# Graph-attention kernel: set-up of x reordered, tile 0's transposes at a lag of 11 slots, range flags by a TensorE transpose, row sums by a constant column

## The edit

- The set-up: x's f16 parts of the first two quarters are made ahead of the pairs, the high and low halves of `xparts` change places, the splits of `xT` and `xwT` are put in other slots, and the first half of `adj` of tile 1 gets its own load.
- Tile 0's transposes, high and low parts and mix run at a lag of 11 slots, not 13; the other tiles keep theirs.
- `xparts` gets a column that holds the constant 16, and the two mix matmuls take it with them (257 and 129 columns, not 256 and 128); the exp no longer writes an accumulator, and the reciprocal reads the sum from PSUM when the mix is done.
- The range flag takes the maximum over f32 `x` rather than over `xT_hi`, in pairs 0 and 1 rather than behind the last pair, and the maximum over partitions goes by a TensorE transpose and a VectorE reduce, not by a GpSimd all-reduce.

```diff
-        xparts = sb("xparts", [P, TILES, 2 * D], f16)
+        xparts = sb("xparts", [P, TILES, 2 * D + 2], f16)
...
+        def back_t(j, r, lag):
+
+            off, u = back(r, lag - 2)
+            i = 2 * j + off
+            if first(i) and exists(i):
+                return off, u
+            off, u = back(r, lag)
+            i = 2 * j + off
+            return (off, u) if not (first(i) and exists(i)) else (-2 * TILES, u)
...
-        X_HIGH_AT = (11, 13)
-        X_LOW_AT = (11, 12, 14, 15)
+        X_HIGH_AT = (13, 15)
+        X_LOW_AT = (14, 15)
+        X_RANGE_AT = (3, 9, 13)
+
+        FLAGS_AT = (4, 5, 6, 10, 11)
...
+                    sp.dma_start(adj[:, 0, 0:N // 2], adj_tiles[:, 0, 0:N // 2]).then_inc(adj_begun[0], 16)
             sp.dma_start(adj[:, 0, N // 2:N], adj_tiles[:, 0, N // 2:N]).then_inc(adj_loaded[0], 16)
-            sp.dma_start(adj[:, 1, :], adj_tiles[:, 1, :]).then_inc(adj_loaded[1], 16)
...
+            nc.gpsimd.memset(xparts[:, :, 2 * D:2 * D + 1], X_SCALE).then_inc(ones_ready, 1)
...
-            pool.wait_ge(flag_local, 1)
-            nc.gpsimd.partition_all_reduce(flag_max[:, :], flag_row[:, :], P,
-                                           bass.bass_isa.ReduceOp.max).then_inc(flag_step_pool, 1)
-            pool.wait_ge(flag_step_pool, 1)
-            nc.gpsimd.tensor_scalar(flag_word[:, :], flag_max[:, :], 1.0, None, ALU.is_gt).then_inc(flag_ready, 1)
...
-                off, g = back(r, T_LAG)
+                off, g = back_t(j, r, T_LAG)
                 i = 2 * j + off
                 if not exists(i):
                     return
-                if g == 0 and first(i):
-                    pe.wait_ge(xT_split, QUARTERS)
-                    pe.wait_ge(xwT_kept, QUARTERS - 1)
+                if first(i) and g in (0, 2):
+                    pe.wait_ge(xT_split, 3 + g // 2)
+                    pe.wait_ge(xwT_kept, 2 + g // 2)
...
-                    nc.tensor.matmul(mixed_ps[:, 0:2 * D], hi, xparts[:, m, :], start=(m == 0), stop=False,
-                                     skip_group_check=True)
-                    last = nc.tensor.matmul(mixed_ps[:, 0:D], lo, xparts[:, m, 0:D], start=False,
+                    nc.tensor.matmul(mixed_ps[:, 0:2 * D + 1], hi, xparts[:, m, 0:2 * D + 1], start=(m == 0),
+                                     stop=False, skip_group_check=True)
+                    last = nc.tensor.matmul(mixed_ps[:, D:2 * D + 1], lo, xparts[:, m, D:2 * D + 1], start=False,
...
-                    if isinstance(j, int) and j == 0 and r == 3:
-                        make_xT(2)
-                        make_xT(3)
+                    if isinstance(j, int) and j == 0 and r in (1, 3):
+                        make_xT(2 + r // 2)
                     transposes(j, r)
+                    if isinstance(j, int) and j == PAIRS and r == 8:
+                        pe.wait_ge(flag_cleared, 1)
+                        pe.wait_ge(flag_local, 1)
+                        nc.tensor.transpose(score_ps[:, 0, 0:P], flag_wide[:, :], ident[:, :]).then_inc(flag_turned, 1)
...
-                nc.scalar.activation(xparts[:, rows, 0:D], x[:, rows, :], ACT.Copy, scale=X_SCALE)\
+                nc.scalar.activation(xparts[:, rows, D:2 * D], x[:, rows, :], ACT.Copy, scale=X_SCALE)\
...
+            x_high(1)
+            xwT_high(0)
             xT_high(1)
-            xwT_high(0)
             keep_xwT(1)
-            x_high(1)
...
-                nc.scalar.activation(part, part, ACT.Exp, bias=shift[:, s:s + 1], scale=1.0 / SCORE_SCALE,
-                                     accum_out=part_sum[:, s, c:c + 1]).then_inc(probs_ready, 1)
+                nc.scalar.activation(part, part, ACT.Exp, bias=shift[:, s:s + 1],
+                                     scale=1.0 / SCORE_SCALE).then_inc(probs_ready, 1)
...
-                    if isinstance(j, int) and j == 0 and r in (5, 7):
-                        keep_xwT(r // 2)
+                    if isinstance(j, int) and j == 0 and r == 9:
+                        keep_xwT(2)
+                        keep_xwT(3)
...
-                    if isinstance(j, int) and j == 0 and r == 3:
-                        xT_high(2)
-                        xT_high(3)
+                    if isinstance(j, int) and j == 0 and r in (3, 5):
+                        xT_high(2 + r // 4)
...
+            def do_x_low(c):
+
+                rows = slice(TILES // QUARTERS * c, TILES // QUARTERS * (c + 1))
+                dve.wait_ge(xparts_hi, c + 1)
+                nc.vector.scalar_tensor_tensor(out=xparts[:, rows, 0:D], in0=x[:, rows, :], scalar=X_SCALE,
+                                               in1=xparts[:, rows, D:2 * D], op0=ALU.mult, op1=ALU.subtract)\
+                    .then_inc(xparts_ready, 1)
+
+            def do_range_flag(c):
+                dve.wait_ge(x_loaded[c], 16)
+                rows = slice(TILES // QUARTERS * c, TILES // QUARTERS * (c + 1))
+                nc.vector.tensor_reduce(flag_parts[:, c:c + 1], x[:, rows, :].rearrange("p a d -> p (a d)"), AX.X, ALU.max,
+                                        apply_absolute_value=True).then_inc(flag_step, 1)
+
+            do_range_flag(0)
+            do_x_low(0)
             dve.wait_ge(xwT_hi_begun, 1)
             split_xT(0)
             nc.vector.scalar_tensor_tensor(out=xwT_lo[:, 0:P], in0=set_up_ps(0)[:, 0:P], scalar=w_scaled[:, :],
                                            in1=xwT_hi[:, 0:P], op0=ALU.mult, op1=ALU.subtract)\
                 .then_inc(xwT_begun, 1)
-
+            dve.wait_ge(b_loaded, 16)
+            nc.vector.tensor_scalar(kink_bias[:, :], b_all[:, 0:1], -KINK * SLOPE, None,
+                                    ALU.mult).then_inc(bias_ready, 1)
+            nc.vector.tensor_scalar(relu_bias[:, :], b_all[:, 0:1], KINK * SLOPE * SCORE_SCALE, None,
+                                    ALU.mult).then_inc(bias_ready, 1)
+            do_x_low(1)
+            split_xwT(0)
             split_xT(1)
...
-                off, g = back(r, LO_LAG)
+                off, g = back_t(j, r, LO_LAG)
...
-                off, u = back(r, (T_LAG + 6, T_LAG + 7, MIX_LAG + 8, MIX_LAG + 8, MIX_LAG + 9, MIX_LAG + 10,
-                                   OFFSET_LAG)[step])
+                off, u = back(r, (MIX_LAG + 8, MIX_LAG + 8, MIX_LAG + 8, MIX_LAG + 9, MIX_LAG + 10, OFFSET_LAG)[step])
                 i = 2 * j + off
                 if u or not exists(i):
                     return
                 s = off % 2
                 if step == 0:
-                    dve.wait_ge(probs_ready, QUARTERS * i + QUARTERS)
-                    nc.vector.tensor_scalar(scaled_sum[:, s, :], part_sum[:, s, :], X_SCALE * PROB_SCALE, TINY_SUM,
-                                            ALU.mult, ALU.add, accum_out=row_sum[:, s:s + 1]).then_inc(sum_ready, 1)
+                    dve.wait_ge(mixed, UNITS * i + UNITS)
+                    nc.vector.reciprocal(inv_sum[:, s:s + 1], mixed_ps[:, 2 * D:2 * D + 1]).then_inc(inv_ready, 1)
                 elif step == 1:
-                    dve.wait_ge(sum_ready, i + 1)
-                    nc.vector.reciprocal(inv_sum[:, s:s + 1], row_sum[:, s:s + 1]).then_inc(inv_ready, 1)
-                elif step == 2:
                     dve.wait_ge(inv_ready, i + 1)
-                    dve.wait_ge(mixed, UNITS * i + UNITS)
-                    nc.vector.scalar_tensor_tensor(out=y_hi[:, s, :], in0=mixed_ps[:, 0:D],
+                    nc.vector.scalar_tensor_tensor(out=y_hi[:, s, :], in0=mixed_ps[:, D:2 * D],
...
+            def do_flags(step):
+
+                n = QUARTERS + 5
+                if step == 0:
+                    dve.wait_ge(max_kept, TILES)
+                    nc.vector.tensor_reduce(flag_score[:, :], row_max[:, :], AX.X, ALU.max,
+                                            apply_absolute_value=True).then_inc(flag_step, 1)
+                elif step == 1:
+                    dve.wait_ge(flag_step, n + 1)
+                    nc.vector.tensor_scalar(flag_both[:, :], flag_score[:, :], 1.0 / FLAG_SCORE, flag_range[:, :],
+                                            ALU.mult, ALU.max).then_inc(flag_step, 1)
+                elif step == 2:
+                    dve.wait_ge(flag_cleared, 1)
+                    dve.wait_ge(flag_step, n + 2)
+                    nc.vector.tensor_scalar(flag_wide[:, 0:1], flag_both[:, :], 2.0, None,
+                                            ALU.min).then_inc(flag_local, 1)
+                elif step == 3:
+                    dve.wait_ge(flag_turned, 1)
+                    nc.vector.tensor_reduce(flag_max[:, :], score_ps[:, 0, 0:P], AX.X, ALU.max).then_inc(flag_found, 1)
+                else:
+                    dve.wait_ge(flag_found, 1)
+                    nc.vector.tensor_scalar(flag_word[:, :], flag_max[:, :], 1.0, None,
+                                            ALU.is_gt).then_inc(flag_ready, 1)
...
+                    do_tail(j, r, 0)
+                    do_low(j, r)
```

(128 more changed lines are left out.)

9 lines of the change are left out of this document (2 added, 7 removed).

## What the kernel has to compute

```python
def _L0_gnn_ref(hidden, adj, W, b):
    hw = hidden[None, :, :] * W[:, None, :]
    e = jnp.einsum('knd,md->knm', hw, hidden) + b[:, None, None]
    e = jax.nn.leaky_relu(e, negative_slope=0.2)
    alpha = jnp.where(adj == 1, e[0], neg)       # neg = -9e15
    ...                                          # 2, 3, 4 take e[1], e[2], e[3]
    alpha = jax.nn.softmax(alpha, axis=-1)
    return alpha @ hidden
x = _layernorm(x + _L0_gnn_ref(x, adj, L0_gnn_W, L0_gnn_b), axis=-1)
```

## Where the time went without the edit

| what | value |
|---|---|
| time of the profiled execution | 507.87 us |
| its span | 506.0 us |
| busy of the span: PE, ACT, DVE, POOL | 464.2, 452.9, 423.4, 393.7 us |
| busy from 300 to 329 us: PE, ACT, DVE, POOL | 28.70, 27.86, 24.73, 24.50 of 29 us |
| busy from 24 to 36 us: PE, ACT, DVE, POOL | 5.45, 8.73, 9.96, 12.00 of 12 us |
| busy from 480 to 506 us: PE, ACT, DVE, POOL | 10.88, 8.17, 11.61, 2.25 of 26 us |
| start of the output activation (`normed`) of two successive tiles | 301.22 and 315.72 us |

### Profiler output for the unedited kernel

How to read it: one execution, slowest core, us unless ns; L and a number is a source line. 1 busy time by engine, 2 the same in 40 slices (tenths; PEclk the granted TensorE clock), 3 DMA queues, 4 the chain that set the end, 5 groups by cost and what they waited for, 6 DMA issues and landing times.

```text
span 506.0 us, 13189 instructions
## 1 busy us (share of the span) xinstructions
PE 464.2 (92%) x3882; PEld 357.3 (71%) x3882; DVE 423.4 (84%) x923; ACT 452.9 (90%) x690; POOL 393.7 (78%) x329
## 2 busy tenths in 40 slices
PE   5847989999999999999999999999999999999780
PEld 4325767777777777777777777777777777777570
DVE  1889998988888888988888888998888888898880
ACT  3877989999999999999999999999999999999850
POOL 0697987888889888888889888888889888887501
PEclk9979999999999999999999999999999999999995
DMA  7933344443334444443333444443333444400000
GB/s 230 381 132 122 133 173 168 173 153 111 123 145 157 171 171 166 171 157 113 123 141 155 171 171 166 171 164 114 119 137 154 171 171 166 171 5 5 5 8 12
DMA packets 14207, 71.49 MB, mean 141 GB/s; under 512 B 1776, under 2 KB 9968, under 8 KB 9968
## 3 DMA queue, kind: packets, MB, share of 16 engines
q1 hardware_dynamic: 13520, 71.31, 39.0%
q10 hardware_dynamic: 672, 0.00, 0.1%
HBM read 69.21 MB, written 2.10 MB: 141 GB/s over the span
## 4 chain that ended last, share of the span: by engine, by line
issue 47%; POOL 36%; PE 6%; DVE 3%; SPq 2%; DMA 2%; POOLq 2%; ACT 0%; DVEq 0%
POOL mask L307 19%; POOL probs L313 14%; DMA adj<-in_adj 2%; PE work_ps L481 2%; PE work_ps L456 2%; POOL var_eps L318 1%; SPq L256 1%; SPq L253 1%; POOL row_max L336 1%; PE work_ps L483 1%; POOL rstd L321 1%; PE score_ps L417 1%; DVE flag_parts L845 1%; PE score_ps L418 1%; PE score_ps L419 1%
## 5 line engine op out<-in xcount | busy, mean ns | idle before, releaser
L313 POOL TENSOR_TENSOR probs<-probs,relu 128x1024 f32<-128x1024 f32 x96 | 229.1, 2387 | 60.4 <-ACT relu L599 57.6
L481 PE MATMUL work_ps<-xparts,probT_hi 128*128 128x256 f16 x1024 | 193.1, 273 | 5.6 <-DVE probT_lo L744 4.7
L744 DVE SCALAR_TENSOR_TENSOR probT_lo<-work_ps,probT_hi 128x512 f16<-128x512 f32 x256 | 174.7, 683 | 14.7 <-ACT probT_hi L628 9.0
L483 PE MATMUL work_ps<-xparts,probT_lo 128*128 128x128 f16 x1024 | 181.1, 219 | 0.0
L628 ACT ACTIVATE probT_hi<-work_ps 128x512 f16<-128x512 f32 x256 | 151.8, 593 | 16.1 <-PE work_ps L456 7.1
L456 PEld LDWEIGHTS work_ps<-ident,probs 128*128 128x128 f32 x1024 | 127.1, 141 | 52.3 <-issue 4.0
L456 PE MATMUL work_ps<-ident,probs 128*128 128x128 f32 x1024 | 154.0, 273 | 3.7 <-DVE probT_lo L744 2.1
L599 ACT ACTIVATE relu<-probs,relu_bias 128x1024 f32<-128x1024 f32 x128 | 146.4, 1144 | 6.7 <-POOL probs L313 3.7
L307 POOL TENSOR_SCALAR mask<-adj 128x1024 bf16<-128x1024 int32 x128 | 137.4, 1074 | 17.2 <-DMA adj<-in_adj 14.8
L617 ACT ACTIVATE probs<-probs,shift 128x1024 f32<-128x1024 f32 x128 | 146.2, 1142 | 0.1
L764 DVE CUSTOM_DVE_ANT_0 probs<-score_ps,mask,chunk_max 128x1024 f32<-128x1024 f32 x96 | 122.1, 1272 | 0.3 <-DVE chunk_max L764 0.3
(11 more groups left out here) (59 smaller groups left out, 229.6 us busy)
## 6 DMA issues: line engine op xcount, KB each, us to landing
adj<-in_adj SPq DMA_DIRECT2D x31, 2048.0 KB, 7.7
x<-in_x SPq DMA_DIRECT2D x4, 512.0 KB, 9.8
adj<-in_adj SPq DMA_DIRECT2D x2, 1024.0 KB, 10.9
out<-normed SPq DMA_DIRECT2D x32, 64.0 KB, 1.5
w_col<-in_L_gnn_W ACTq DMA_DIRECT2D x1, 2.0 KB, 4.4
b_all<-in_L_gnn_b ACTq DMA_DIRECT2D x1, 2.0 KB, 7.0
```

The costliest lines, as they stand in the source:

```text
L313: nc.gpsimd.tensor_tensor(part, part, relu[:, c % 2, :], ALU.add).then_inc(leaky_ready, 1)
L481: nc.tensor.matmul(mixed_ps[:, 0:2 * D], hi, xparts[:, m, :], start=(m == 0), stop=False, skip_group_check=True)
L483: last = nc.tensor.matmul(mixed_ps[:, 0:D], lo, xparts[:, m, 0:D], start=False, stop=(m == TILES - 1), skip_group_check=True)
L744: nc.vector.scalar_tensor_tensor(out=probT_lo[:, g % 4, :], in0=trans_ps[:, g % 3, :], scalar=PROB_SCALE, in1=probT_hi[:, g % 4, :], op0=A ...
```

## A guess before measuring

It took TensorE and ScalarE together to bind the middle, and chains of waits the two ends. End 7.0, drain 1.5, start 3 and middle 3.5 sum to 15 us, so 508.3 - 15 = 493.3 us, range 487 to 499.5.

## Timing with the edit

Slower: a run takes 0.67% more time than it did.

| | before | after |
|---|---|---|
| time, median | 508.64 us (508.19 to 509.75) | 512.47 us (511.61 to 512.67) |
| profiled execution / its span | 507.87 / 506.0 us | 512.60 / 510.8 us |
| start of `normed`, third tile | 102.19 us | 113.64 us |
| start of `normed`, 29th tile | 471.76 us | 484.42 us |
| start of `normed`, 32nd (last) tile | 502.11 us | 505.54 us |

After against before is 1.0067, with a 95% interval of 1.0055 to 1.008: the change makes the kernel slower, by 3.8 us by the two medians and by 3.4 us by the ratio, and 15 us less was forecast.

A forecast was written before the change was run, and what follows sets the result against it.

The forecast's parts named there:

- The gain at the end: Behind the last tile: the new flag, found in idle gaps, replaces the wait for GpSimd's all-reduce; about 7.0 us less.
- The gain booked for the middle: Middle tiles: without the accumulator's read, 0.36 us per tile on ScalarE, 0.12 us per tile gained over 30 tiles, 3.5 us.
- a net gain of 1.5 us: Behind the last pair: four reductions of about 1.21 us leave dense VectorE, three return in the second pair; 1.5 us net.
- 3 us for the start: First tiles: two of four splits move to where VectorE waits, and TensorE gets tile 0's transposes earlier; 3 us less.
- would bind soon after: Middle: TensorE, with two columns more per block, would soon limit the gain, so 0.12 of 0.36 us per tile was taken.
- end and drain: Behind the last pair: 7.0 us from the all-reduce's removal and 1.5 us net from reductions leaving VectorE.
- The rival named as the strongest: Every tile: reciprocal and low part delay y by some 0.5 us, ending at 513 us; slower was given 0.03.

## Afterwards

### Why the prediction was wrong

Forecast were 493.3 us, 15 us less than before; measured were 512.47 us, 3.8 us more (ratio 1.0067). The gain at the end was right. Two costs at the start, of about equal size, were not seen, and each was booked as a gain; together they are 10.7 us. The gain booked for the middle was a small loss.

**Main cause, first half: work was moved from the drain (the stretch behind the last pair) into a VectorE that was already full.** The prediction said that of four range reductions three come back in the second pair of tiles (pair 1), and took a net gain of 1.5 us. It set no price on VectorE's time there, where VectorE was busy for 10.70 of 12 us from 60 to 72 us and 11.65 from 72 to 84 us, before the change. With the range work moved back behind the last pair, the kernel took 506.82 us (0.9959 of before), 5.5 us less than with the whole change: the third tile's output pass came 9.1 us earlier and the end took 3.7 us longer. About 5 of the 9.1 us are the small flag chain at the end of pair 1 (five instructions that make one number of the maxima), which the prediction did not price at all: with the chain alone behind the last pair the kernel took 508.34 us (0.9983). Two of its instructions, on four elements per partition, took 2.01 and 0.97 us, each ending with GpSimd's running instruction; TensorE stood idle for 2.95 us until VectorE's next result, and then had a granted clock of 0.75 over 12 us, where it was 1.00 before the change. With these two cut into single columns, same place and same steps, the two took 0.9 us together and the kernel 508.54 us (0.9993).

**Main cause, second half: the lag of 11 slots for tile 0.** The prediction took 3 us for the start, from the splits moved ahead and from tile 0's transposes coming earlier. The lag alone is a loss of 5.7 us: with tile 0's transposes, high and low parts and mix back at 13 slots the kernel took 506.82 us (0.9955). Earlier in program order is not earlier in time. At 11 slots TensorE stood idle for 7.7 us in all before tile 0's transposes until the exps were done, with tile 1's scores behind them in its queue, and ScalarE waited for the transposes before tile 1's relu; with the lag back at 13 the wait for the exp was 1.3 us, and from 26 to 48 us TensorE did 116 matmuls, not 92. The rest of this term was right: with the lag and the range work both undone, the third tile's output pass came at 99.78 us, 2.8 us ahead of the old kernel with the constant column (102.62), which is what the splits moved ahead, with the other parts of the new set-up order, are worth.

Undoing both gave 501.68 us (0.9857), so the two losses are 10.7 us together, and they are what turns a change worth 7.3 us into a loss of 3.4 (by the ratios).

**The middle was of the wrong sign.** Forecast was a gain of 3.5 us from dropping the accumulator's read of the exp, 0.36 us a tile on ScalarE. ScalarE did shrink, from 316.97 to 309.75 us busy in 330, and the pair of tiles grew from 28.43 to 28.52 us. With the constant column alone in the old kernel it took 1.7 us more (1.0034). TensorE was at 326.48 of 330 us, and the prediction said itself that it "would bind soon after"; it was binding already. The two extra columns for each of a tile's 32 blocks are paid by the engine that had no slack: the matmul behind one of 257 columns starts 3.3 ns later than behind one of 256, which over a pair's 64 blocks is 0.21 us, a part of which TensorE got back in shorter waits.

**The end was right.** From the last tile's variance to its output pass 1.35 us, where 8.35 passed: 7.0 us, the forecast term. From the 29th to the last tile the gain was 9.2 us, against 8.5 forecast for end and drain; 3.7 of the 9.2 came from the range work that pair 1 paid for. Behind the start of the last output pass the changed kernel took 5.3 us against 3.9 before. The five runs that share its new end took 4.5 to 4.8 us, so a part of it goes with the new end; no run explains it.

The rival named as the strongest, the reciprocal delaying y in every tile by 0.5 us, did not come: 0.05 us a tile is all that the middle lost, in the old kernel with the constant column too. That this rival named 513 us, next to the 512.47 measured, is chance. The real way to the other side lay in the first 100 us, which the prediction had treated as slack of engines that wait, without asking which engine they wait for.

### What to carry to other kernels

Before work is moved out of the drain, read the busy time of its engine in the stretch that receives it: 3.7 us saved at the end cost 9.1 us where VectorE was at 89 and 97% of its time, and about a third of that was two tiny instructions waiting for GpSimd. A shorter lag only helps if its input is ready by then; otherwise an in-order engine holds the next tile's work behind the wait. Taking work off one of two nearly full engines gained nothing here, as a little was added to the other: ScalarE lost 0.31 us of work a tile, and the tile took 0.05 us longer.

### What the runs showed that I had not expected

A VectorE instruction on 128x4 elements can take 2.01 us beside GpSimd, against 0.16 us where GpSimd is idle, while the same work on single columns took 0.08 us each beside GpSimd's addition (0.15 us each in the second group of four, 0.58 us in all). The Trainium skill, "VectorE: DVE Perf Modes", section "Mode 2×_2P — use both read ports for one tensor", says that the mode which uses both ports splits the access pattern in half along its outermost dimension that is not one. A single column has no such dimension, and the trace agrees with that reading: no wait on 128x1, a wait on 128x4. No run tried two or three columns.

It also matters who starts first. Before the change a split of 128x1024 began at 64.23 us, GpSimd's addition behind it, and took 1.22 us; after it, the same split began 0.35 us behind the addition and took 3.38.

The two losses, in different stretches, added up nearly to the decimal: the third norm moved by 9.1 and 4.9 us alone and by 13.9 us together.
